# Conv-pair kernel: one quadrant of the first layer's product held as two bf16 parts

## The chip, the cores and the metric

The kernel runs on one core of a Trainium2 chip. The metric is the device time of one execution in microseconds (us); the median of several runs counts. TensorE multiplies and transposes (PE in the profile, its weight loads are PEld), VectorE is DVE, ScalarE is ACT, GpSimd is POOL, SyncE (SP) issues the transfers.

## The reference

Two layers work on x of shape 256 x 256 x 64, one after the other. Cut to what matters:

```python
def layer_0(z):                     # 256 x 256 positions, 64 channels
    z_norm = layer_norm(z, ln_w, ln_b)
    a = (z_norm @ W_ap + b_ap) * sigmoid(z_norm @ W_ag + b_ag) * mask
    b = (z_norm @ W_bp + b_bp) * sigmoid(z_norm @ W_bg + b_bg) * mask
    out = einsum('bikc,bkjc->bijc', a, b)       # one 256 x 256 x 256 product per channel
    return z + (out @ W_z + b_z)

def layer_1(x1):
    x = layer_norm(x1, ln1_w, ln1_b)
    left, right = sigmoid(x @ left1) * (x @ left2), sigmoid(x @ right1) * (x @ right2)
    p = layer_norm(einsum('nsre,nkre->nske', left, right), ln2_w, ln2_b)
    return x1 + (p @ out_w) * sigmoid(x @ gate)
```

## The kernel before

Each 256 x 256 plane is cut into four quadrants of 128 x 128 positions. A *step* `m` is eight columns of a quadrant (`COLS` = 8, 16 steps a quadrant), 128 x 8 x 64 words. Steps 0 to 63 (`z`) normalise the input, steps 64 to 127 (`x`) finish the first layer and normalise its result for the second, steps 128 to 191 (`p`) finish the second. Steps 96 to 111 are the third quadrant of the first layer's product, q = 2.

The product of a quadrant is *contraction* q: sixteen *units* of four channels each. `contract` (L1451, matmuls at L1468) makes a unit of eight f32 products into a PSUM bank. After two units ScalarE's `fill_quadrant` (L1028, copy at L1045) moves the group of eight channels into `quad`, and signals `quad_done`. In contractions 0, 1 and 2 VectorE has to multiply each unit's operand by the mask first: `mask_unit` (L1158, product at L1169), in the same order as the units; TensorE waits for `masked_v`.

An `x` step goes over the engines like this:

- TensorE `turn` (L1473, transposes at L1491): the eight columns of `quad` transposed, two columns at a time, into the PSUM tile `ps_t`.
- ScalarE `turn_out` (L967, L978): a copy of `ps_t` into `opair`, or, for odd steps from 97 on, into the memory of `masks`. ScalarE's `put_bias_of` (L965) puts the bias into the PSUM tile of the mix.
- TensorE `mix` (L1494, L1517): product with `W_z`, doubled on a block diagonal in `w_out` (the steps of the fourth quadrant use `w_pairs`), into `ps_w` or `ps_x`.
- VectorE `add` (L1260, L1263): the input x, loaded by SyncE's `load_x` (L654), plus the mix. Then `statistics` (L1197).
- GpSimd `root` (L847: `var` at L851, `rstd` at L853) and `centre` (L856, L872); VectorE `normalise` (L1279, L1283); `low` makes the low bf16 half of each word, on GpSimd for odd steps (L879), on VectorE for even ones (L1290).
- TensorE `turn_x` (L1522, L1528): eight bf16 transposes of `words`, high and low halves interleaved. ScalarE `xt_out` (L996) copies them to `xt`, SyncE `store_xt` (L708) stores two steps at once.

The order on every engine is one list of *ticks*, written out in `schedule()`. A tick has at most one unit and one new step, and `LAGS` says how many ticks after its own a step's stages come: for an `x` step turn 0, mix 1, add 2, statistics and root 3, centre and normalise 4, low 5, transposes of `words` 6; for the steps 94 and 95 centre comes at 4, normalise at 5 and 6, low at 6 and 7, the transposes at 7 and 8. An engine works its ticks off strictly in order. Steps 80 to 95 start in the ticks ahead of contraction 2 and end in its first ones; steps 96 to 111 start one per tick beside contraction 3, which has no masks.

SyncE issues transfers in the same list. In contraction 2 it also issues `restore` (L749), eight transfers of 1 MB that bring back the spilled operand, each after a group of the contraction, and near its end the four chunk loads for the next stage (`load_chunk`, L673, which waits for the `xt` stores of the quadrant before) and then the loads of x for steps 96 to 99.

## Time and profile before

| | us |
|---|---|
| median of 3 runs (lowest, highest) | 894.71 (892.49, 899.08) |
| the profiled execution: its time, its span | 895.35, 893.5 |
| busy in the span: PE, DVE, ACT, POOL | 787.1, 670.5, 591.9, 601.3 |
| contraction 2, contraction 3, from the timeline | 369.5 to 402.6, 402.6 to 458 |

The profile is of one execution. Its time stands beside its span; the difference lies around the kernel's instructions. Start times are counted from the span's start. Matmuls are pipelined: the duration of one is its latency, and the distance from start to start is what it costs in a stream. In the timeline, equal rows are merged: the second column is then the time from the first start to the last end. f32 products of 128 columns are two records each.

### The profile page before, as it was taken

The page shows a single profiled execution, that of the slowest core. Times are in us where ns is not written, and L with a number is a line of the kernel's source. Part 1 is how long each engine was busy: PE and PEld are TensorE (multiplying, and loading weights), DVE is VectorE, ACT ScalarE, POOL GpSimd, SP SyncE. Part 2 cuts the span into 40 slices and gives each one's busy share as a digit, 9 for nine tenths or more (in the row PEclk, how much of TensorE's full clock was granted, in tenths as well). Part 3 has the DMA queues.
Part 4 walks back from the last instruction along what each step waited for, and adds up shares of the span by engine and source line. Part 5 has one row for each costly group of instructions (what it writes and reads, how often), then busy time and mean ns, then how long its engine had stood idle before and what let it go on. Part 6 is the DMA issues. An engine that isn't in the chain of part 4 may idle for free.

```text
span 893.5 us, 25158 instructions
## 1 busy us (share of the span) xinstructions
PE 787.1 (88%) x9246; PEld 760.2 (85%) x9246; DVE 670.5 (75%) x1967; ACT 591.9 (66%) x816; POOL 601.3 (67%) x581
## 2 busy tenths in 40 slices
PE   3765767699899999999999999999999999899775
PEld 2655656699898999899998998999999999899775
DVE  6999998885799689974677887159924993277695
ACT  3999897477575378535677776368835883367674
POOL 6989996541799069924996666347933883289686
PEclk9999899899999999999999999999999999999999
DMA  4446664889997289599767789939952996957685
GB/s 133 117 119 192 204 198 153 283 291 352 289 353 244 78 245 349 154 310 353 222 189 223 235 273 326 335 120 325 325 177 79 307 310 213 319 193 228 220 270 181
DMA packets 154448, 211.89 MB, mean 237 GB/s; under 512 B 10712, under 2 KB 92888, under 8 KB 152280
## 3 DMA queue, kind: packets, MB, share of 16 engines
q1 hardware_dynamic: 153764, 210.21, 73.0%
q8 instruction: 75, 1.23, 0.6%
q14 instruction: 45, 0.37, 0.1%
q10 hardware_dynamic: 564, 0.08, 0.1%
HBM read 126.37 MB, written 83.89 MB: 235 GB/s over the span
## 4 chain that ended last, share of the span: by engine, by line
PE 42%; POOL 19%; DVE 13%; issue 12%; DMA 6%; ACT 6%; SPq 3%; POOLq 0%; DVEq 0%; ACTq 0%
PE bank L1468 16%; POOL rstd L853 7%; PE bank L1447 6%; PE ps_w L1517 6%; PE bank L1448 6%; POOL words L872 5%; DVE stats L1197 5%; DMA xin<-in_x_dram 4%; PE ps_t L1491 3%; POOL words L879 2%; DVE words L1283 2%; POOL xin L885 2%; DMA chunk<-xt 2%; PE ps_x L1528 1%; PE ps_x L1517 1%
## 5 line engine op out<-in xcount | busy, mean ns | idle before, releaser
L1468 PE MATMUL bank<-rhs,lhs 128*128 128x128 f32 x1536 | 225.8, 280 | 6.6 <-DVE lhs L1166 4.6
L1468 PEld LDWEIGHTS bank<-rhs,lhs 128*128 128x128 f32 x1536 | 199.1, 195 | 8.1 <-issue 6.4
L853 POOL TENSOR_TENSOR rstd<-var,minus_half 128x8 f32<-128x8 f32 x112 | 199.4, 1781 | 8.8
L851 POOL TENSOR_TENSOR var<-stats,c_eps 128x8 f32<-128x8 f32 x112 | 30.9, 276 | 186.8 <-DVE stats L1197 186.6
L879 POOL TENSOR_TENSOR words<-words 128x504 bf16<-128x504 f32 x96 | 103.8, 1081 | 52.3 <-DVE words L1283 51.3
L960 ACT ACTIVATE sig<-bank 128x512 f32<-128x512 f32 x192 | 114.7, 610 | 30.6 <-PE bank L1448 28.5
L872 POOL TENSOR_TENSOR words<-xin,stats 128x504 f32<-128x504 f32 x116 | 123.4, 1065 | 10.0 <-PE ps_x L1528 6.5
L996 ACT ACTIVATE xt<-ps_x 128x1024 bf16<-128x1024 bf16 x96 | 98.2, 1023 | 37.6 <-PE ps_x L1528 30.9
L1197 DVE BATCH_NORM_STATS2 stats<-xin 128x6 f32<-128x128 f32 x464 | 114.6, 283 | 7.0 <-DMA xin<-in_x_dram 6.6
L1528 PE MATMUL ps_x<-ident_b,words 128*128 128x128 bf16 x1024 | 81.3, 224 | 31.9 <-POOL words L879 31.0
L1283 DVE TENSOR_TENSOR words<-words,rstd 128x504 f32<-128x504 f32 (+1 forms) x112 | 77.9, 696 | 40.3 <-POOL words L872 38.9
L1517 PE MATMUL ps_w<-w_out,opair 128*128 128x128 f32 x704 | 97.7, 282 | 9.0 <-ACT opair L980 9.0
L1468 PE MATMUL bank<-rhs,quad 128*128 128x128 f32 x512 | 101.4, 280 | 0.9 <-DVE rhs L1140 0.9
L1528 PEld LDWEIGHTS ps_x<-ident_b,words 128*128 128x128 bf16 x1024 | 66.4, 101 | 40.2 <-POOL words L879 36.2
L1197 DVE BATCH_NORM_STATS2 stats<-lhs 128x6 f32<-128x128 f32 x192 | 44.9, 283 | 73.5 <-ACT lhs L1045 73.5
L1517 PEld LDWEIGHTS ps_w<-w_out,opair 128*128 128x128 f32 x704 | 86.3, 193 | 11.5 <-ACT opair L980 11.5
L1468 PEld LDWEIGHTS bank<-rhs,quad 128*128 128x128 f32 x512 | 78.4, 194 | 1.1 <-DVE rhs L1140 1.1
L885 POOL TENSOR_TENSOR xin<-xin,words 128x512 f32<-128x512 f32 x51 | 70.7, 1387 | 10.6 <-DVE words L1297 9.1
L1447 PE MATMUL bank<-w_rhs,chunk 128*128 128x128 bf16 x512 | 65.0, 223 | 13.6 <-ACT chunk L1007 12.0
L980 ACT ACTIVATE opair<-ps_t,ln 128x512 f32<-128x512 f32 x64 | 49.8, 778 | 39.0 <-PE ps_t L1491 38.2
L1146 DVE TENSOR_TENSOR rhs<-bank,sig 128x512 f32<-128x512 f32 x96 | 64.9, 677 | 12.6 <-ACT sig L960 12.4
L1447 PE MATMUL bank<-w_both,chunk 128*128 128x128 bf16 x512 | 67.8, 226 | 3.1 <-DVE quad L1146 1.2
(166 smaller groups left out, 2172.5 us busy)
## 6 DMA issues: line engine op xcount, KB each, us to landing
chunk<-xt SPq DMA_DIRECT2D x80, 512.0 KB, 4.9
xin<-in_x_dram SPq DMA_DIRECT2D x116, 256.0 KB, 4.0
xt<-xt SPq DMA_DIRECT2D x56, 512.0 KB, 5.3
x<-xin SPq DMA_DIRECT2D x52, 256.0 KB, 4.5
xin<-x SPq DMA_DIRECT2D x51, 256.0 KB, 5.2
out_dram<-xin SPq DMA_DIRECT2D x51, 256.0 KB, 4.6
spill<-lhs SPq DMA_DIRECT2D x8, 1024.0 KB, 5.7
chunk<-xcol SPq DMA_DIRECT2D x16, 512.0 KB, 5.0
```

Source lines behind the costliest of these rows:

```text
L853: g.tensor_tensor(rstd[:, m % 2], var[:, m % 2], minus_half[:, :], ALU.pow).then_inc(rooted, 1)
L872: g.tensor_tensor(centred_in(m)[:, :, lo:], src[:, :, lo:], stats[:, m % 4, :, 1:2].broadcast_to([P, COLS, C - lo]), ALU.subtract).then_in ...
L879: g.tensor_tensor(parts[:, n, :, 1:, 0], words[:, n, :, 1:], parts[:, n, :, 1:, 1], ALU.subtract).then_inc(low_p, 1)
L885: g.tensor_tensor(tile_of(m), tile_of(m), gt[:, m % 2], ALU.add).then_inc(summed, 1)
L960: a.activation(sig[:, s], v[:, 0:C, :], ACT.Sigmoid).then_inc(gated, 1)
L996: a.activation(dst.rearrange("p g j r -> p j g r"), ps_x[:, place_of_x(m)].rearrange("p j (g r) -> p j g r", r=GRP), ACT.Copy).then_inc(xt ...
L1197: last = v.bn_stats(stats[:, m % 4, c:c + 2, :].rearrange("p a s -> p (a s)"), src)
L1283: v.tensor_tensor(centred_in(m)[:, :, lo:], centred_in(m)[:, :, lo:], root_of(m).unsqueeze(2).broadcast_to([P, COLS, C - lo]), ALU.mult).t ...
L1447: mm(ps[:, n, :], x_vec, w[:, 0, :], start=True, stop=False)
L1468: last = mm(bank[:, n], operand_of(q // 4, "lhs", kh)[:, c, :], operand["rhs"][:, kh, c, :], start=kh == 0, stop=kh == HALVES - 1)
L1517: last = mm(mixed_in(m)[:, 2 * n:2 * n + 2, :], opair_of(m)[:, n, :], w[:, :], start=layer == 1, stop=True, skip_group_check=layer == 0)
L1528: last = nc.tensor.transpose(ps_x[:, place_of_x(m), n, :], parts[:, m % WORDS, n].rearrange("p c a -> p (c a)"), ident_b[:, :])
```

## The change

Quadrant 2 is held in place as two bf16 parts of each f32 word. Its high 16 bits are the first part as they stand; VectorE's new `split` computes word minus high part and writes it, as bf16, over the low 16 bits. It does that in eight instructions, one a group, two ticks after the group's last unit (the last one in the tick behind the contraction). Steps 96 to 111 then turn the parts (eight bf16 transposes in place of four f32 ones), ScalarE copies 1024 bf16 words instead of 512 f32 ones, and the mix multiplies each column's two parts by `W_z`, which is also held in two bf16 parts: sixteen bf16 products of 64 columns in place of four f32 products of 128. GpSimd makes these parts of `W_z` with three small instructions (`prepare_z`) in contraction 2.

```diff
+            def prepare_z(n):
+
+                if n == 0:
+                    pool.wait_ge(masked_v, 2 * UNITS)
+                    ins = g.tensor_tensor(raw_z, w_pairs[:, 0:C], w_pairs[:, C:2 * C], ALU.add)
+                else:
+                    pool.wait_ge(z_prepared, n)
+                    if n == 1:
+                        ins = g.tensor_copy(w_z[:, 0, :], raw_z)
+                    else:
+                        ins = g.tensor_tensor(w_z[:, 1, :], raw_z, w_z[:, 0, :], ALU.subtract)
+                ins.then_inc(z_prepared, 1)
...
+                unit = unit_at(t)
+                if unit and unit[0] == SPLIT_Q and 8 <= unit[1] < 11:
+                    prepare_z(unit[1] - 8)
...
-                if m < P_BASE:
+                if in_parts(m):
+                    a.activation(overs_of(m), ps_ov, ACT.Copy).then_inc(turned_out, 1)
+                elif m < P_BASE:
                     a.activation(opair_of(m), ps_t[:, :, :], ACT.Copy).then_inc(turned_out, 1)
...
+            def split(n):
+
+                dve.wait_ge(quad_done, after(GROUPS_C * SPLIT_Q + n))
+                cs = slice(CG * n, CG * (n + 1))
+                v.tensor_tensor(quad_parts[:, :, cs, 0], quadrant(SPLIT_Q)[:, :, cs], quad_parts[:, :, cs, 1],
+                                ALU.subtract).then_inc(split_v, 1)
...
+                past = unit_at(t - 2)
+                if past and past[0] == SPLIT_Q and past[1] % 2 and past[1] < UNITS - 1:
+                    split(past[1] // 2)
+                if unit_at(t - 1) == (SPLIT_Q, UNITS - 1):
+                    split(GROUPS_C - 1)
...
+                    if in_parts(m):
+                        pe.wait_ge(split_v, GROUPS_C)
+                        for n in range(COLS):
+                            last = nc.tensor.transpose(ps_ov[:, n, :], quad_parts[:, c0 + n].rearrange(
+                                "p c a -> p (c a)"), ident_b[:, :])
+                        last.then_inc(turned, 1)
+                        return
...
+                    if in_parts(m):
+                        pe.wait_ge(z_prepared, 3)
+                        for n in range(COLS):
+                            for part in range(2):
+                                last = mm(mixed_in(m)[:, n, :], overs_of(m)[:, n, :], w_z[:, part, :],
+                                          start=False, stop=part == 1, skip_group_check=True)
+                        last.then_inc(mixed, 1)
+                        return
```

On VectorE, in contraction 2 from mask 4 on, the order before. Here `rhs<-rhs,masks` is a `mask_unit`, `words<-words,rstd` a `normalise` (of step 94, then 95), `words<-words` the `low` of step 94, and `xin<-xin,ps_w` the `add` of step 96:

```order
942 L1169 TENSOR_TENSOR rhs<-rhs,masks 128x2x512 [waits masks_turned,made]
943 L1283 TENSOR_TENSOR words<-words,rstd 128x8x63 [waits rooted,centred_p]
944 L1169 TENSOR_TENSOR rhs<-rhs,masks 128x2x512 [waits masks_turned,made]
945 L1290 TENSOR_TENSOR words<-words 128x8x63 [waits normed]
946 L1169 TENSOR_TENSOR rhs<-rhs,masks 128x2x512 [waits masks_turned,made]
947 L1283 TENSOR_TENSOR words<-words,rstd 128x8x63 [waits rooted,centred_p]
948 L1169 TENSOR_TENSOR rhs<-rhs,masks 128x2x512 [waits masks_turned,made] x9
949 L1263 TENSOR_TENSOR xin<-xin,ps_w 128x512 [waits x_landed2,mixed]
```

And now, `quad<-quad` being a `split`:

```order
942 L1204 TENSOR_TENSOR rhs<-rhs,masks 128x2x512 [waits masks_turned,made]
943 L1211 TENSOR_TENSOR quad<-quad 128x128x8 [waits quad_done]
944 L1325 TENSOR_TENSOR words<-words,rstd 128x8x63 [waits rooted,centred_p]
945 L1204 TENSOR_TENSOR rhs<-rhs,masks 128x2x512 [waits masks_turned,made]
946 L1332 TENSOR_TENSOR words<-words 128x8x63 [waits normed]
947 L1204 TENSOR_TENSOR rhs<-rhs,masks 128x2x512 [waits masks_turned,made]
948 L1211 TENSOR_TENSOR quad<-quad 128x128x8 [waits quad_done]
949 L1325 TENSOR_TENSOR words<-words,rstd 128x8x63 [waits rooted,centred_p]
950 L1204 TENSOR_TENSOR rhs<-rhs,masks 128x2x512 [waits masks_turned,made] x2
951 L1211 TENSOR_TENSOR quad<-quad 128x128x8 [waits quad_done]
```

The first two splits stand ahead of the `normalise` of step 94 and of step 95; from there on a split follows every second mask, and each of them waits for ScalarE's fill of its group.

On TensorE, at the start of contraction 3: the turn of step 96, unit 1, the turn of step 97 and the mix of step 96, before:

```order
2481 L1491 MATMUL ps_t<-ident,quad 128x128 [waits quad_done,turned_out]
2482 L1491 MATMUL ps_t<-ident,quad 128x128 x3
2483 L1468 MATMUL bank<-rhs,lhs 128x128 x8
2484 L1491 MATMUL ps_t<-ident,quad 128x128 [waits quad_done,turned_out]
2485 L1491 MATMUL ps_t<-ident,quad 128x128 x3
2486 L1517 MATMUL ps_w<-w_out,opair 128x128 [waits biased,added,turned_out]
2487 L1517 MATMUL ps_w<-w_out,opair 128x128 x3
```

And now:

```order
2481 L1531 MATMUL ps_t<-ident_b,quad 128x128 [waits split_v,turned_out]
2482 L1531 MATMUL ps_t<-ident_b,quad 128x128 x7
2483 L1515 MATMUL bank<-rhs,lhs 128x128 x8
2484 L1531 MATMUL ps_t<-ident_b,quad 128x128 [waits split_v,turned_out]
2485 L1531 MATMUL ps_t<-ident_b,quad 128x128 x7
2486 L1571 MATMUL ps_w<-masks,opair 128x64 [waits biased,z_prepared,added,turned_out]
2487 L1571 MATMUL ps_w<-masks,opair 128x64 x15
```

The places are the same; the turns are eight instructions instead of four and wait for all eight splits, the mix is sixteen instead of four.

## Rows read from the trace of the kernel before

**Rows 1.** The chain that ended last, by line, 413 to 458 us

```profile
by line: POOL words L872 27.4%; issue 23.8%; POOL rstd L853 22.8%; POOL words L879 9.0%; DVE stats L1197 6.7%; DVE words L1290 6.6%; POOL var L851 3.4%; DVE words L1283 0.6%; POOLq L863 0.3%; POOLq L850 0.2%; DVEq L1262 0.1%
```

**Rows 2.** Windows: stretch, length, busy PE, PEld, DVE, ACT, POOL, clock, DMA, GB/s

```profile
420.00:458.00 38.00, 37.84 (x371) 36.65 (x370) 24.72 (x69) 26.53 (x38) 37.22 (x36) 1.00 0.73 219
```

**Rows 3.** Timeline of POOL: start, duration, line, names, idle before

```profile
412.99 0.21 POOL L851 TENSOR_TENSOR var<-stats,c_eps 128x8 f32<-128x8 f32 x1 [26.38 <-DVE stats L1197]
...
421.31 1.02 POOL L879 TENSOR_TENSOR words<-words 128x504 bf16<-128x504 f32 x1
...
428.73 1.03 POOL L879 TENSOR_TENSOR words<-words 128x504 bf16<-128x504 f32 x1
```

**Rows 4.** Timeline of PE in contraction 3: turn, mix, transposes of words

```profile
426.49 0.60 PE L1491 MATMUL ps_t<-ident,quad 128*128 128x128 f32 x4
426.92 1.06 PE L1517 MATMUL ps_w<-w_out,opair 128*128 128x128 f32 x8
428.00 0.62 PE L1528 MATMUL ps_x<-ident_b,words 128*128 128x128 bf16 x8
```

**Rows 5.** Timelines of DVE, PE and SP, and time to landing, step 96

```profile
411.14 0.69 DVE L1263 TENSOR_TENSOR xin<-xin,ps_w 128x512 f32<-128x512 f32 x1 [15.50 <-PE ps_x L1517]
...
406.96 1.06 PE L1517 MATMUL ps_w<-w_out,opair 128*128 128x128 f32 x8
...
399.94 1.12 SPq L654 DMA_DIRECT2D xin<-in_x_dram  x2
...
xin<-in_x_dram SPq DMA_DIRECT2D x1, 256.0 KB, 11.1
```

**Rows 6.** Timeline of SP, and a window (columns as in rows 2)

```profile
389.42 0.55 SPq L708 DMA_DIRECT2D xt<-xt  x1
396.68 1.75 SPq L673 DMA_DIRECT2D chunk<-xt  x4
...
390.00:395.00 5.00, 5.00 (x47) 5.00 (x46) 5.00 (x5) 1.33 (x2) 0.00 (x0) 1.00 0.96 283
```

**Rows 7.** Timelines of DVE, POOL, PEld and PE in contraction 2

```profile
377.37 1.25 DVE L1169 TENSOR_TENSOR rhs<-rhs,masks 128x1024 f32<-128x1024 f32 x1
379.55 0.69 DVE L1283 TENSOR_TENSOR words<-words,rstd 128x504 f32<-128x504 f32 x1 [0.93 <-POOL words L872]
...
383.91 0.67 DVE L1283 TENSOR_TENSOR words<-words,rstd 128x504 f32<-128x504 f32 x1
384.51 11.13 DVE L1169 TENSOR_TENSOR rhs<-rhs,masks 128x1024 f32<-128x1024 f32 x9
...
377.50 2.02 POOL L872 TENSOR_TENSOR words<-xin,stats 128x504 f32<-128x504 f32 x1
...
384.66 1.95 POOL L879 TENSOR_TENSOR words<-words 128x504 bf16<-128x504 f32 x1 [1.75 <-DVE words L1283]
...
384.04 3.65 PEld L1468 LDWEIGHTS bank<-rhs,lhs 128*128 128x128 f32 x32 [0.16 <-DVE rhs L1169]
...
387.72 0.61 PE L1528 MATMUL ps_x<-ident_b,words 128*128 128x128 bf16 x8
```

**Rows 8.** The gate product, sixteen records, and what follows; its weight loads (min/median/max ns)

```profile
601.33 0.19 PE L1542 MATMUL ps_x<-w_gate,masks 128*128 128x64 bf16 x1
...
601.80 0.80 PE L1517 MATMUL ps_w<-w_out,opair 128*128 128x128 f32 x5
...
L1542 PEld LDWEIGHTS ps_x<-w_gate,masks x8: 98/98/103, 601.3 to 601.7; 128*128 128x128 bf16 x8
```

**Rows 9.** Groups of 404 to 458 us: busy us, mean ns

```profile
L996 ACT ACTIVATE xt<-ps_x 128x1024 bf16<-128x1024 bf16 x10 | 10.2, 1024 | 3.5 <-PE ps_x L1528 3.5
```

**Rows 10.** Windows (columns as in rows 2)

```profile
130.00:134.00 4.00, 2.40 (x37) 2.12 (x34) 4.00 (x20) 3.36 (x5) 3.91 (x4) 1.00 0.55 177
...
366.00:370.00 4.00, 2.21 (x20) 1.90 (x19) 4.00 (x8) 2.03 (x3) 3.92 (x5) 0.94 0.47 134
370.00:374.00 4.00, 4.00 (x25) 4.00 (x25) 4.00 (x9) 0.60 (x1) 3.96 (x3) 0.63 0.17 66
```

More of the change, by code:

```diff
@@ L48 @@
              ("p", 1, 1), ("p", 1, 0), ("p", 0, 0), ("p", 0, 1)]
+SPLIT_STAGE, SPLIT_Q = 6, 2
 X_BASE, P_BASE, LAST_BASE, M_END = 4 * STEPS, 8 * STEPS, 11 * STEPS, 12 * STEPS
@@ L405, in triangle_layers @@
         quad_0 = quad[:, :, :].rearrange("p j c -> p (j c)")
+        quad_parts = quad_0.bitcast(BF16).rearrange("p (j c a) -> p j c a", c=C, a=2)
         def quadrant(q):
@@ L424, in triangle_layers @@
         mask_kj, mask_ki = masks[:, 0], masks[:, 1]
+        raw_z = masks[:, 1, 0, 0:C]
+        w_z = masks[:, 1, 1, 0:C].bitcast(BF16).rearrange("p (a c) -> p a c", c=C)
         xin = sb("xin", [P, RING, COLS, C])
@@ L435, in triangle_layers @@
         opair = sb("opair", [P, COLS // 2, P])
+        overs = opair[:, :, :].rearrange("p n k -> p (n k)").bitcast(BF16).rearrange("p (t k) -> p t k", k=P)
         stats = sb("stats", [P, 4, COLS, 3])
@@ L456, in triangle_layers @@
         ps_t = ctx.enter_context(nc.psum_tensor("ps_t", [P, COLS // 2, P], F32))
+        ps_ov = ps_t[:, :, :].rearrange("p n j -> p (n j)").bitcast(BF16).rearrange("p (t j) -> p t j", j=P)
         mask_table = ps_t[:, :, :].rearrange("p (kh op) j -> p kh op j", op=2)
@@ L498, in triangle_layers @@
         contracted, quad_done = sem("contracted"), sem("quad_done")
+        split_v, z_prepared = sem("split_v"), sem("z_prepared")
         turned, turned_out = sem("turned"), sem("turned_out")
@@ L581, in triangle_layers, with overs_of, in_parts @@
         opair_2 = masks[:, 0].rearrange("p h n -> p (h n)").rearrange("p (n k) -> p n k", k=P)
+        overs_2 = masks[:, 0].rearrange("p h n -> p (h n)").bitcast(BF16).rearrange("p (t k) -> p t k", k=P)
         def opair_of(m):
             return opair_2 if PAIRED <= m < P_BASE and m % 2 else opair[:, :, :]
+        def overs_of(m):
+            return overs_2 if PAIRED <= m and m % 2 else overs
+        def in_parts(m):
+            return m // STEPS == SPLIT_STAGE
         def pairs_of_buffers(m):
```

## Prediction

> **What bounds the kernel now.** I read the chain of work that ended last first, cut to the stretch of the changed steps. Those are the sixteen steps 96 to 111 (quadrant 2 of the first layer's product), which run beside contraction 3, from 404 to 458 us. From 413 us on the chain goes over GpSimd's `words`, `rstd` and `var` lines, with VectorE's steps between, and no TensorE line is in it [rows 1]. The busy time of the stretch looks otherwise: from 420 to 458 us TensorE is busy for 37.84 of 38 us. But GpSimd is too, for 37.22 us [rows 2]. The two timelines settle it. GpSimd's instructions follow each other without a gap and repeat every 428.73 - 421.31 = 7.42 us, two steps [rows 3]. TensorE fills the same period, yet waits some 0.2 us in it: the transposes of `words` stand at 428.00 us, where the work ahead of them (the mix from 426.92 us, eight records at 0.11 us) was through at 427.81 [rows 4]. So TensorE needs about 7.2 us of each 7.42, and GpSimd needs all of them. **GpSimd sets the pace of the changed steps, TensorE runs just behind it.**
>
> What starts that GpSimd sequence? Its first `var` stands at 412.99 us after 26.38 us of idling [rows 3]. It waits for the statistics, those for the first `add`, at 411.14 us. The waits view names a TensorE group there, but `add(96)` needs only mix 96, which TensorE began at 407 us and had ended at 408.0. Its other wait is the load of x for step 96. That was issued at 399.94 us and landed 11.1 us later, at 411.04 [rows 5]. **The sequence is started by a DMA.** SyncE issued the load behind four chunk loads that it could issue only from 396.68 us, when the last `xt` store, issued at 389.42 us, had landed [rows 6]. That store follows the transposes of step 95 at 387.72 us, and these follow `normalise(95)` and `low(95)`, at 383.91 us on VectorE and 384.66 us on GpSimd [rows 7]. Exactly there, in contraction 2, VectorE gets the new work.
>
> **The change part by part.**
>
> *The mix.* Before, a step's mix is four f32 products, 0.89 us from 426.92 to 427.81. After, it is sixteen bf16 products with 64 moving columns. The gate product of the second layer has this form: sixteen stand between 601.33 and 601.80 us, so 0.029 us each [rows 8]. The new mix takes 16 x 0.029 = 0.46 us, which frees 0.43 us a step, 16 x 0.43 = 6.9 us in all. The lower bound of the new price is this row, the upper bound the f32 mix it replaces (0.89). I take the row, as form, widths and type are the same. The Trainium skill speaks against it: "TensorE: Matmul & The Clock Gate", section "Back-to-back issue gap", gives about 81 ns for each product of a stream in which weight loads and products alternate, at 128 columns. By that the mix would take 16 x 81 = 1.3 us and cost 0.4 us a step instead of freeing 0.43. The gate rows at 29 ns do not agree for 64 columns.
>
> *The turn.* Four f32 transposes are a block of 0.60 us with its drain, eight bf16 ones, those of `words`, one of 0.62 us [rows 4]. Nothing changes.
>
> *What the 0.43 us buys.* TensorE's period falls from 7.2 to 6.4 us, GpSimd's stays 7.42, and TensorE waits longer for `low`. Worth: 0. In the next stage, from 458 us, the chain still has no TensorE line that would use it up to 540 us. What would be lost if the cover were not there is the first rival.
>
> *ScalarE.* Its copy of the turned block grows from 512 f32 words to 1024 bf16 ones. The nearest row is the copy of the same form for `xt`, 1.02 us [rows 9]. ScalarE is busy for 26.53 of 38 us, so idle for 2.2 us of each 7.42 [rows 2]; two such copies would fit in, even if the old ones had cost nothing, and the mix that waits for them is a tick away. Worth: 0.
>
> *GpSimd.* `prepare_z` adds three instructions of 64 words at ticks 8 to 10 of contraction 2. GpSimd is idle there, until 412.99 us. Worth: 0.
>
> *VectorE's eight splits.* Each is one subtraction of 1024 words with three operands in SBUF. The nearest row is the mask product of the same size: 1.25 us at 377.37, and nine in 11.13 us from 384.51, of which one waited some 0.9 us for GpSimd, so (11.13 - 0.9) / 9 = 1.14 us each [rows 7]. That is the lower bound. The upper one is `low` on GpSimd, with the same 16-bit halves: 1.02 us for 504 words [rows 3], so 2.1 us for 1024. I take 1.15, as engine and size are those of the mask. They cost nothing where VectorE runs ahead. It does so from 388 us on: before, it is through its masks at 384.51 + 11.13 = 395.6 us, while TensorE, at some 1.8 us a unit (two between 384.04 and 387.72), begins the ninth of its sixteen at 388.2, ends the last at 402.6 and turns step 96 one unit later, at 404.3. But the first two splits lie ahead of `normalise(94)` and `normalise(95)`. Step by step:
>
> - Mask 4 starts at 377.37 us and ends at 378.6. GpSimd's `centre(94)`, begun at 377.50, takes 2.02 us, where an operation of its size takes 1.02 [rows 3], so it stood still while the mask ran, and got its turn between two instructions of VectorE [rows 7].
> - Split 0 comes after mask 4, lets `centre` finish (379.5) and ends at 380.65. `normalise(94)` starts there and not at 379.55: 1.1 us late. So are `rstd` and `centre` of step 95 on GpSimd, and mask 6, which ends at 385.15 instead of 383.98.
> - TensorE's weight loads already wait 0.16 us for mask 6 until 384.04 us [rows 7], so contraction 2 stands until 385.2.
> - Split 1 follows mask 6. `normalise(95)` starts at 386.3 (383.91 before), mask 7 ends at 388.05 (385.65), `low(95)` at 389.0 (386.6). TensorE, through with unit 6 at 387.0, waits until 388.1, runs unit 7 to 389.9 and the transposes of step 95 until 390.35: 2.2 us late.
> - From there VectorE does two masks and a split in 3 x 1.15 = 3.45 us, TensorE two units in some 3.6 us; the lag stays near 2.5 us. The last split waits for ScalarE's fill of group 7, ends near 407.3 us, and turn 96 stands at 407.4 instead of 404.3. Mix 96 is ready at 410.5 us.
>
> So the step 95 store leaves at 391.5 us, 2.1 us late. Does x 96 land later too? The DMA engines were busy without pause until 395 us (a share of 0.96 from 390 to 395, at 283 GB/s) [rows 6]. If they still have a backlog when the delayed transfers arrive, nothing is lost; if not, all of 2.1 us. The delayed ones are this store (0.5 MB) and restore 3 (1 MB), whose turn comes with the end of unit 7. Their 1.5 MB at 283 GB/s are 5.3 us, so the work ahead of them ran out at about 390 us, just when restore 3 now comes. A new transfer needs a time to get going, so most of the delay goes through. I take 1.5 us, between 0 and 2.2. x lands at 412.5 us, mix 96 is there by then, and the whole GpSimd sequence moves by 1.5 us. Nothing in it can take that back, as it has no gap.
>
> **Sum**: gain of TensorE 0, loss 1.5 us. The profiled execution took 895.35 us (span 893.5), so 896.85; it lies 0.64 us above the median of the three runs, 894.71. Against the median: **896.2 us**. A measurement of this kernel tells about 1% (8.9 us) from no change, and this is far below.
>
> **The rivals.**
>
> 1. *TensorE does set the pace.* For it: it is busy for 37.84 of 38 us. Against: the idle ahead of its transposes, and GpSimd without any. Then 6.9 us come back, less the 1.5: 894.7 - 5.4 = 889.3 us. Chance 0.08.
> 2. *The DMA backlog hides the delay.* Load of x as before: 894.7 us. Chance 0.20.
> 3. *TensorE's clock falls.* The granted clock fell to half once before in this contraction: between 366 and 370 us TensorE was busy for 2.21 of 4 us, and from 370 to 374 the grant was 0.63 in the mean, so for most of it 1.2 GHz instead of 2.4 [rows 10]. My two stalls at 384.0 and 387.0 us leave 1.8 busy of 4.0 us. Against: from 130 to 134 us it was busy for 2.40 of 4 us, and kept the whole clock. Price (1 - 0.63) x 4 = 1.5 us more in units 7 and 8, so also in the store: 897.7 us. Chance 0.18.
> 4. *The split is dear*, 2.1 us by its upper bound. VectorE then needs 2 x 1.15 + 2.1 = 4.4 us for two units against 3.6; over six such pairs that is 4.8 us, so mix 96 is ready at 415.3 us and no longer before x, and the sequence starts 4.2 us late: 894.7 + 4.2 = 898.9 us. It decides from 1.6 us a split on. Against: on GpSimd `low` costs what `centre` does, so the halves add nothing there. Chance 0.07.
> 5. *The small products are dear*: a weight load of this form lasts 98 ns [rows 8]; if nothing overlaps, the mix takes 16 x 0.098 = 1.57 us, 0.68 more than now, and a step of TensorE 3.6 + 0.68 = 4.3 us against GpSimd's 3.71. It decides as soon as a mix grows by more than 0.1 us. Price 16 x 0.58 = 9.3 us, and the 1.5: 905.5 us. The gate rows speak against it. Chance 0.03. (The figure of the Trainium skill's page named above would lead to this rival's result, with 0.4 us a mix.)
>
> **How the numbers follow.** Forecast 0.44 (895.5 to 897.5 us), the five rivals 0.56 together. The range takes in rivals 2 and 3, 4, a part of 1, and the spread that the runs of before show (892.49 to 899.08): 891.5 to 901.0 us. Faster by over 1% needs more than TensorE's whole gain: 0.01. Slower by over 1% is rival 5, and 0.01 for an excess of 4: 0.04. Within 1%: 0.95.
>
> **What would show it.** Sixteen products of a mix in 0.46 us; a GpSimd sequence with the same 7.42 us period and no gap, started 1.5 us later; TensorE waiting some 0.5 us a step ahead of the transposes of `words`; VectorE's split at 1.15 us; the transposes of step 95 two us late. Wrong if the period of the steps shrinks, if x of step 96 lands at the old distance from the start, or if the splits are longer than 1.6 us.

## The result, and the profile after

The changed kernel takes **899.41 us** in the median of 20 runs (893.99 to 902.54), the kernel before 896.44 us in 20 runs beside it (892.49 to 899.08). The ratio is 1.0035, 95% interval 1.0021 to 1.0049: 3.1 us slower by the ratio (3.0 by the two medians), and within 1%. The profiled execution of the changed kernel has a span of 897.5 us.

First the stretch of the changed steps, which the forecast said would keep its pace. The chain that ended last by line (419 to 458 us), the window as in [rows 2], and GpSimd's timeline as in [rows 3]:

```profile
by line: POOL rstd L883 28.9%; POOL words L902 25.7%; issue 23.9%; POOL words L909 8.9%; POOL var L881 4.1%; DVE stats L1239 4.0%; DVE words L1332 3.8%; DVE words L1325 0.3%; POOLq L893 0.3%; POOLq L880 0.1%; DVEq L1304 0.1%
...
420.00:458.00 38.00, 35.99 (x524) 35.51 (x524) 26.31 (x71) 30.79 (x39) 37.17 (x36) 1.00 0.70 215
...
419.12 0.21 POOL L881 TENSOR_TENSOR var<-stats,c_eps 128x8 f32<-128x8 f32 x1 [23.55 <-DVE stats L1239]
...
434.79 1.03 POOL L909 TENSOR_TENSOR words<-words 128x504 bf16<-128x504 f32 x1
...
442.21 1.03 POOL L909 TENSOR_TENSOR words<-words 128x504 bf16<-128x504 f32 x1
```

The chain is GpSimd's again, its period 442.21 - 434.79 = 7.42 us as in [rows 3], and TensorE now has idle time. But the sequence starts at 419.12 us, where it started at 412.99. This execution was 0.96 us behind that of before at 364 us already, so the stretch between costs **5.2 us**, not 1.5. The turn, the mix and the transposes of `words` on TensorE, as in [rows 4]:

```profile
427.27 0.61 PE L1531 MATMUL ps_t<-ident_b,quad 128*128 128x128 bf16 x8
427.72 0.63 PE L1571 MATMUL ps_w<-masks,opair 128*128 128x64 bf16 x16
428.19 0.61 PE L1590 MATMUL ps_x<-ident_b,words 128*128 128x128 bf16 x8
```

The mix takes 428.19 - 427.72 = 0.47 us start to start, half of the 0.89 of before, and the eight bf16 transposes what four f32 ones took.

Now contraction 2, where VectorE got the splits (L1211). VectorE, then GpSimd, then TensorE, the places of [rows 7]:

```profile
378.33 1.25 DVE L1204 TENSOR_TENSOR rhs<-rhs,masks 128x1024 f32<-128x1024 f32 x1
379.51 2.23 DVE L1211 TENSOR_TENSOR quad<-quad 128x1024 bf16<-128x1024 f32 x1
381.62 0.68 DVE L1325 TENSOR_TENSOR words<-words,rstd 128x504 f32<-128x504 f32 x1
...
385.96 1.39 DVE L1211 TENSOR_TENSOR quad<-quad 128x1024 bf16<-128x1024 f32 x1
387.20 0.72 DVE L1325 TENSOR_TENSOR words<-words,rstd 128x504 f32<-128x504 f32 x1
387.79 2.40 DVE L1204 TENSOR_TENSOR rhs<-rhs,masks 128x1024 f32<-128x1024 f32 x2
390.06 1.42 DVE L1211 TENSOR_TENSOR quad<-quad 128x1024 bf16<-128x1024 f32 x1
391.30 2.41 DVE L1204 TENSOR_TENSOR rhs<-rhs,masks 128x1024 f32<-128x1024 f32 x2
397.29 1.38 DVE L1211 TENSOR_TENSOR quad<-quad 128x1024 bf16<-128x1024 f32 x1 [3.58 <-ACT quad L1080]
...
388.00 6.61 POOL L909 TENSOR_TENSOR words<-words 128x504 bf16<-128x504 f32 x1 [3.04 <-DVE words L1325]
...
389.11 2.05 PE L1515 MATMUL bank<-rhs,lhs 128*128 128x128 f32 x16 [0.96 <-DVE rhs L1204]
394.66 0.62 PE L1590 MATMUL ps_x<-ident_b,words 128*128 128x128 bf16 x8 [3.50 <-POOL words L909]
```

`low(95)` took 1.95 us before; here it lasts **6.61 us**, from 388.00 to 394.61. VectorE runs five instructions without a gap meanwhile, until 391.30 + 2.41 = 393.71; only then, when VectorE waits for ScalarE's fill, does the product come through. TensorE stands for 3.50 us for it, and its transposes of step 95 are at 394.66 us, against 387.72. What followed, as windows and on SyncE and VectorE:

```profile
392.00:395.00 3.00, 0.34 (x6) 0.34 (x7) 1.71 (x2) 0.00 (x0) 2.94 (x3) 1.00 0.78 199
395.00:396.00 1.00, 1.00 (x10) 1.00 (x8) 0.00 (x0) 0.68 (x1) 0.49 (x2) 0.68 1.06 426
396.00:398.00 2.00, 2.00 (x12) 2.00 (x11) 0.71 (x1) 1.25 (x2) 0.00 (x0) 0.50 0.26 79
398.00:400.00 2.00, 2.00 (x16) 2.00 (x16) 2.00 (x3) 0.00 (x0) 0.00 (x0) 0.81 0.73 204
...
396.37 0.56 SPq L725 DMA_DIRECT2D xt<-xt  x1
399.94 1.75 SPq L690 DMA_DIRECT2D chunk<-xt  x4
404.76 1.02 SPq L671 DMA_DIRECT2D xin<-in_x_dram  x2
...
417.27 0.69 DVE L1305 TENSOR_TENSOR xin<-xin,ps_w 128x512 f32<-128x512 f32 x1 [3.54 <-PE ps_w L1571]
```

After TensorE's 0.34 busy us of 3, its grant fell to 0.50, that is 1.2 GHz. By the mean grants TensorE's work lost 0.32 + 1.00 + 0.38 = 1.7 us between 395 and 400 us. The store, the chunk loads and the loads of x all left late (before: 389.42, 396.68, 399.94 us, [rows 5, 6]), and at last `add(96)` at 417.27 us waited for TensorE's mix, which began at 416.60 us, not for x as in [rows 5].

### The profile page after: what moved, and what is told of

Its sections match the earlier page's. It is cut to its first block, busy times and chain, and to the rows that moved or that the text cites. A ratio compares the mean times of both kernels' runs of the same rounds, so it can differ in the third digit from the quotient of the medians.

```text
span 897.5 us, 25569 instructions
## 1 busy us (share of the span) xinstructions
PE 779.7 (87%) x9438; PEld 752.8 (84%) x9438; DVE 680.8 (76%) x1975; ACT 597.6 (67%) x816; POOL 604.4 (67%) x584
## 4 chain that ended last, share of the span: by engine, by line
PE 40%; POOL 19%; DVE 12%; issue 12%; ACT 7%; DMA 6%; SPq 3%; POOLq 0%; DVEq 0%; ACTq 0%
PE bank L1515 13%; POOL rstd L883 7%; PE bank L1494 6%; PE bank L1495 6%; PE ps_w L1579 6%; POOL words L902 5%; DVE stats L1239 4%; PE ps_t L1545 3%; POOL words L909 3%; POOL xin L915 2%; DVE words L1325 2%; DMA chunk<-xt 2%; PE ps_x L1590 2%; DMA xin<-in_x_dram 1%; ACT chunk L1042 1%
## 5 line engine op out<-in xcount | busy, mean ns | idle before, releaser
L909 POOL TENSOR_TENSOR words<-words 128x504 bf16<-128x504 f32 x96 | 108.1, 1126 | 53.6 <-DVE words L1325 52.9
L902 POOL TENSOR_TENSOR words<-xin,stats 128x504 f32<-128x504 f32 x116 | 123.4, 1064 | 10.9 <-PE ps_x L1590 6.5
L1579 PE MATMUL ps_w<-w_out,opair 128*128 128x128 f32 x640 | 89.5, 283 | 9.6 <-ACT opair L1015 9.4
L1579 PEld LDWEIGHTS ps_w<-w_out,opair 128*128 128x128 f32 x640 | 78.6, 193 | 12.1 <-ACT opair L1015 12.0
```

Source lines behind the costliest of these rows:

```text
L902: g.tensor_tensor(centred_in(m)[:, :, lo:], src[:, :, lo:], stats[:, m % 4, :, 1:2].broadcast_to([P, COLS, C - lo]), ALU.subtract).then_in ...
L909: g.tensor_tensor(parts[:, n, :, 1:, 0], words[:, n, :, 1:], parts[:, n, :, 1:, 1], ALU.subtract).then_inc(low_p, 1)
L1579: last = mm(mixed_in(m)[:, 2 * n:2 * n + 2, :], opair_of(m)[:, n, :], w[:, :], start=layer == 1, stop=True, skip_group_check=layer == 0)
```

## The experiments

Each kernel ran 6 to 12 times, in turns with the kernel before, whose median was 895.93 to 896.13 us (the first row is the result above). "Shift" is how much later than before (412.99 us) the first `var` of step 96 starts in the profiled execution, less the lag that this execution had at 364 us: the price of the disputed stretch by itself. "At step 112" is the same for the transposes of `words` of step 112, the first behind the sixteen steps (482.28 us before): the price of both stretches.

| kernel | median us | ratio (95%) | longest GpSimd op, 376 to 406 us | shift us | at step 112, us |
|---|---|---|---|---|---|
| the change | 899.41 | 1.0035 (1.0021 to 1.0049) | low(95) 6.61 | +5.2 | +5.1 |
| the change again | 898.60 | 1.0031 (1.0005 to 1.0057) | var 6.07, cast 14.27 | +4.5 | +4.5 |
| splits only | 898.23 | 1.0026 (1.0000 to 1.0051) | var 6.08, cast 3.52 | +5.3 | +3.6 |
| mask 8 waits for low(95) | 897.01 | 1.0022 (0.9997 to 1.0047) | subtraction of z 14.36 | +1.5 | +0.7 |
| splits 0 and 1 in place | 897.76 | 1.0013 (0.9999 to 1.0028) | var 6.07 | +4.7 | +4.3 |
| split 0 in place | 896.92 | 1.0011 (0.9993 to 1.0029) | var 4.80 | +3.3 | +3.1 |
| split 1 in place | 903.12 | 1.0086 (1.0058 to 1.0113) | low(95) 13.49 | +10.9 | +10.2 |
| all splits last | 893.34 | 0.9987 (0.9964 to 1.0010) | 2.02 | +0.3 | +0.3 |
| before, low moved | 892.82 | 0.9968 (0.9951 to 0.9986) | 2.02 | +1.1 | -1.5 |
| before, x early | 891.35 | 0.9948 (0.9928 to 0.9968) | 2.02 | -3.1 | -3.3 |
| before, low moved, x early | 892.89 | 0.9972 (0.9949 to 0.9995) | 1.97 | -3.1 | -0.9 |
| change, splits last, low moved | 890.25 | 0.9939 (0.9917 to 0.9960) | 2.02 | +2.4 | -3.4 |
| the same, x early | 888.74 | 0.9908 (0.9884 to 0.9933) | 2.02 | -1.6 | -6.1 |

The last column orders the kernels nearly as the ratios do. In all rows but one the difference in time by the ratio lies 1.2 to 3.1 us below it, also where nothing was lost; the exception is the kernel in which mask 8 waits (+0.7 against +2.0).

**1. All splits last.** Splits 0 to 5 follow mask 15, splits 6 and 7 come a tick later.

```diff
-                past = unit_at(t - 2)
-                if past and past[0] == SPLIT_Q and past[1] % 2 and past[1] < UNITS - 1:
-                    split(past[1] // 2)
+                if unit and unit[0] == SPLIT_Q:
+                    for n in {15: (0, 1, 2, 3, 4, 5)}.get(unit[1], ()):
+                        split(n)
                 if unit_at(t - 1) == (SPLIT_Q, UNITS - 1):
-                    split(GROUPS_C - 1)
+                    for n in (6, 7):
+                        split(n)
```

> All eight splits are moved behind VectorE's masks (six after mask 15, two in the next tick); turn, copy and mix stay in parts. Theory (the loss is the delay of step 95's normalise and low in contraction 2, which the xt store, the loads of x and so GpSimd's sequence follow; the cheaper mix is worth nothing, as GpSimd sets the pace of contraction 3): GpSimd's low of step 95 takes 2 us as before instead of 6.6, TensorE's stall of 3.5 us ahead of the transposes of step 95 is gone, the first var of contraction 3 stands within 1 us of its old place, the period of two steps stays 7.42 us. Time: that of before, ratio 0.999 to 1.001. Rival A (the loss lies in the steps in parts themselves, their copies of 1024 words or the wait for all splits): the ratio stays at 1.003 to 1.004. Rival B (TensorE sets the pace, and its gain was only covered by the loss): 0.993.

GpSimd's `low(95)`, VectorE's eight splits, and the wait of `add(96)`:

```profile
384.17 1.95 POOL L909 TENSOR_TENSOR words<-words 128x504 bf16<-128x504 f32 x1 [1.75 <-DVE words L1325]
...
395.33 10.25 DVE L1211 TENSOR_TENSOR quad<-quad 128x1024 bf16<-128x1024 f32 x8
410.91 0.69 DVE L1305 TENSOR_TENSOR xin<-xin,ps_w 128x512 f32<-128x512 f32 x1 [5.32 <-DMA xin<-in_x_dram]
```

With the splits out of the masks, contraction 2 runs as before and x is the last wait again. The whole loss is gone, and this kernel has the cheap mix (0.47 us) for nothing: its transposes of `words` stand at 427.78 and, two steps on, at 435.20 us, 7.42 apart as before. That fits both halves of the forecast, the worth of 0 and the place of the loss; by the interval a gain of up to 3 us is not excluded. One split costs 10.25 / 8 = 1.28 us.

**2. Mask 8 waits for `low(95)`**, so that GpSimd can run while VectorE stands; the rest is the change.

```diff
+                if (q, u) == (SPLIT_Q, 8):
+                    dve.wait_ge(*low_by(X_BASE + 2 * STEPS - 1))
```

> The changed kernel with one wait more: VectorE issues mask 8 only after GpSimd's low of step 95 is done. Theory (GpSimd's low of step 95 lasted 6.6 us because VectorE ran five instructions with two inputs in SBUF without a gap beside it, and GpSimd got the memory port only after them): low of step 95 takes about 1.2 + 1.0 us, the transposes of step 95 come 3 to 4 us earlier than in the changed kernel, TensorE keeps its clock behind them, and 3 to 4 of the 5 us between the two profiles' starts of GpSimd's sequence are back: ratio 1.000 to 1.002. Rival (low was long for a reason of its own, such as its queue or its operands): it stays at 6 us, VectorE now stands still for it, and the kernel is slower than the changed one, ratio 1.004 to 1.008.

GpSimd, and the wait of `add(96)`:

```profile
387.22 1.95 POOL L909 TENSOR_TENSOR words<-words 128x504 bf16<-128x504 f32 x1 [3.04 <-DVE words L1327]
...
390.71 14.36 POOL L862 TENSOR_TENSOR masks<-masks 128x64 bf16<-128x64 f32 x1
...
412.84 0.69 DVE L1307 TENSOR_TENSOR xin<-xin,ps_w 128x512 f32<-128x512 f32 x1 [4.60 <-DMA xin<-in_x_dram]
```

The product takes 1.95 us again, the transposes of step 95 start at 390.22 us, and x lands at 412.8: a shift of 1.5 us, the forecast's chain link by link. So starvation, a GpSimd instruction kept waiting through a series of VectorE instructions, is what the forecast lacked in this stretch. The 14.36 us of a 64-word subtraction is the same mechanism on an instruction that nobody waits for before 410 us. The ratio is 1.0022, just above the expected 1.000 to 1.002, and its interval overlaps with the change's: the runs do not separate the two, only the traces do.

**3. Splits 0 and 1 in place**, the others last; later **split 0 alone** and **split 1 alone**. The edit is that of experiment 1 with another table (`{3: (0,), 5: (1,), 15: (2, 3, 4, 5)}`, `{3: (0,), 15: (1, 2, 3, 4, 5)}`, `{5: (1,), 15: (0, 2, 3, 4, 5)}`).

> The changed kernel with only splits 0 and 1 in their places of the change (ticks 3 and 5 of quadrant 2, between two masks); splits 2 to 5 come after mask 15, 6 and 7 a tick later. Before it we know: all splits last gives 0.9987 of the kernel before, the change 1.0035. Theory 'starvation': splits 0 and 1, with no mask free of a neighbour between low(94) and low(95), alone keep GpSimd's low product of step 95 out of the shared memory port; the low product takes over 4 us, turn_x(95) starts at about 394, first variance product of step 96 later than before by 3 us or more, ratio 1.002 to 1.005, about 898.5 us. Rival 'the six later splits between masks cost': low(95) takes 1.95 us, turn_x(95) within 2.5 us of the kernel before, ratio 1.000 to 1.001.

> Only split 0 stands between two masks (tick 3 of quadrant 2), splits 1 to 5 after mask 15, 6 and 7 a tick later. So far: all last 0.9987, splits 0 and 1 in place 1.0013. In that kernel and in the one with splits and old products a 0.2 us variance product of GpSimd that was issued while split 0 ran took 6.1 us, until VectorE's first idle moment. Theory 'split 0 starts the starvation': the same product again takes over 3 us here (VectorE's next gap comes after mask 6, some 1.3 us sooner than with split 1), the turn of step 95 starts at 388.5 to 392, ratio 1.000 to 1.001. Rival 'it takes both splits': every GpSimd operation between 376 and 396 us under 2.3 us, ratio 0.999.

> Only split 1 stands between two masks (tick 5 of quadrant 2), the others as in the kernel before this one in the list. Theory 'split 0 starts the starvation': no GpSimd operation over 2.3 us between 376 and 396 us; the normalising of step 95 comes 1.3 us later by split 1 itself, turn_x(95) at about 388.6, ratio 1.000 (about 896). Rival 'any split within VectorE's series starves': GpSimd's low product of step 95, or another operation there, takes over 4 us, ratio 1.001 to 1.004.

With splits 0 and 1, VectorE and GpSimd:

```profile
378.65 2.23 DVE L1211 TENSOR_TENSOR quad<-quad 128x1024 bf16<-128x1024 f32 x1
...
384.23 1.41 DVE L1211 TENSOR_TENSOR quad<-quad 128x1024 bf16<-128x1024 f32 x1
388.42 0.68 DVE L1325 TENSOR_TENSOR words<-words,rstd 128x504 f32<-128x504 f32 x1 [2.78 <-POOL words L902]
...
379.59 6.07 POOL L881 TENSOR_TENSOR var<-stats,c_eps 128x8 f32<-128x8 f32 x1
...
389.18 1.95 POOL L909 TENSOR_TENSOR words<-words 128x504 bf16<-128x504 f32 x1 [0.80 <-DVE words L1325]
```

Here `low(95)` is quick and the victim is the `var` of eight words ahead of it, which takes 0.20 us elsewhere. It ends at 385.66 us, VectorE's gap-free series at 384.23 + 1.41 = 385.64. The theory named the wrong victim, yet the shift of 4.7 us is nearly the same; the ratio, 1.0013, is under the 1.002 to 1.005 that it expected, and its interval (0.9999 to 1.0028) holds the rival's figures too, so it is the trace that decides. With split 0 alone the same `var` takes 4.80 us, over the 3 us expected:

```profile
379.61 4.80 POOL L881 TENSOR_TENSOR var<-stats,c_eps 128x8 f32<-128x8 f32 x1
```

It ends at 384.41 us, VectorE's series (mask 6, 383.13 + 1.22) at 384.35. Split 1 alone was expected to be nearly harmless, by the rival to cost up to 1.004, and was the worst of all, 1.0086. VectorE, GpSimd, TensorE:

```profile
384.35 10.31 DVE L1204 TENSOR_TENSOR rhs<-rhs,masks 128x1024 f32<-128x1024 f32 x9
394.57 2.58 DVE L1211 TENSOR_TENSOR quad<-quad 128x1024 bf16<-128x1024 f32 x2
...
384.52 13.49 POOL L909 TENSOR_TENSOR words<-words 128x504 bf16<-128x504 f32 x1 [3.04 <-DVE words L1325]
...
398.06 1.03 PE L1591 MATMUL ps_x<-ident_b,words 128*128 128x128 bf16 x8 [10.38 <-POOL words L909]
```

`low(95)` stood through nine masks and two splits, and ended 0.86 us after the last of them (397.15). The nine masks took 10.31 us, 1.15 each with nothing let in between; in [rows 7] the same nine took 11.13 and let `low(95)` in after the first. So "split 0 starts it" is refuted: either split does, and which GpSimd instruction is hit differs.

**4. Splits only.** The turns and products are those of before, on words whose lower half holds the second part, so the mixed words differ from the reference.

```diff
-                if in_parts(m):
+                if False:
                     a.activation(overs_of(m), ps_ov, ACT.Copy).then_inc(turned_out, 1)
...
+                    if False:
                         for n in range(COLS):
                             last = nc.tensor.transpose(ps_ov[:, n, :], quad_parts[:, c0 + n].rearrange(
...
-                    if in_parts(m):
-                        pe.wait_ge(z_prepared, 3)
+                    if False:
```

> The changed kernel with its eight splits and the three small GpSimd operations on z where the change has them, but with the turns, ScalarE's copies and the mix products of steps 96 to 111 as in the kernel before, on the 32-bit words (whose lower half now holds the second part, so the mixed words differ from the reference). It tells the price of the splits from the gain of the cheaper products. Theory 'GpSimd sets the pace in steps 96 to 111, the cheaper products are worth nothing': ratio as in the change, 1.0035, within 0.0015 (about 899.5 us). Rival 'the products gave back part of it': the ratio is higher by up to the 6.9 us that the forecast counted for TensorE, 1.006 to 1.011.

1.0026 against 1.0035 and 1.0031: by the runs the cheap products are worth nothing beside the splits, as forecast. The trace shows more. The chain that ended last, 418 to 458 us:

```profile
by line: PE bank L1515 53.7%; PE ps_w L1579 13.4%; PE ps_t L1546 12.0%; PE ps_x L1579 11.2%; PE ps_x L1590 10.1%
```

It is all TensorE's, at 3.62 us a step (transposes of `words` at 426.67, 430.28 and 433.90 us), faster than the 3.71 of the kernel before and of the change. So from a shift of 5.3 us only 3.6 are left at step 112.

**5. The change again.**

> The changed kernel, unaltered, a second time: a second profile of it and a second comparison. Theory 'the starvation of step 95's low product is what the change costs and comes in every execution': low product over 4 us again, turn_x(95) near 394, ratio 1.0035 within 0.0015. Rival 'the starved operation was a chance of one execution': low product 1.95 us in this profile, with the turn of step 95 at 389 to 390, and the ratio as before all the same, so that the price stood elsewhere.

```profile
378.91 6.07 POOL L881 TENSOR_TENSOR var<-stats,c_eps 128x8 f32<-128x8 f32 x1
...
388.50 1.94 POOL L909 TENSOR_TENSOR words<-words 128x504 bf16<-128x504 f32 x1 [0.80 <-DVE words L1325]
...
391.76 14.27 POOL L860 CAST masks<-masks 128x64 bf16<-128x64 f32 x1
...
391.50 0.61 PE L1590 MATMUL ps_x<-ident_b,words 128*128 128x128 bf16 x8
```

Between the two theories: the ratio is there again, the starvation too, but on another instruction. Both profiled executions of one kernel keep GpSimd waiting for 5 to 6 us in this stretch, once at `low(95)`, once at the `var` before it. In this second one the granted clock stayed at 1.00 from 384 to 412 us, and the shift was 4.5 us all the same: the fall of the clock is not what the loss needs.

**6. The other engines' share: `low` moved, x early.** In the kernel before, and in the change with splits last, the `low` of steps 97, 99 to 111 goes to VectorE (first diff); and SyncE issues the loads of x for steps 96 to 99 at tick 8 of quadrant 2, ahead of the store and chunk loads of step 95 (second).

```diff
-    return m < X_BASE and (m<48 or m%2==1) or X_BASE <= m < P_BASE and (m % 2 == 1 or m >= X_BASE + 3 * STEPS)
+    return m < X_BASE and (m<48 or m%2==1) or X_BASE <= m < P_BASE and (
+        m % 2 == 1 and not X_BASE + 2 * STEPS <= m < X_BASE + 3 * STEPS or m >= X_BASE + 3 * STEPS)
```

```diff
-    _ahead = next(t for t, tick in enumerate(TICKS) if tick[3] == (_q, UNITS - 4))
+    _ahead = next(t for t, tick in enumerate(TICKS) if tick[3] == (_q, UNITS - (8 if _q == 2 else 4)))
```

> The kernel before, with the low step of the odd steps 97 to 111 moved from GpSimd to VectorE. That takes 1.0 us from GpSimd's 7.42 us for two steps. Theory (GpSimd sets the pace of contraction 3 and TensorE is 0.2 us behind it): TensorE becomes the bound at 7.2 us, so eight periods give 1.6 us, ratio 0.998. Rival (TensorE sets the pace already): nothing, 1.000. Rival (VectorE becomes the bound, or the next stage takes the gain back): 1.000 or above.

> Both together: the low steps of 97 to 111 on VectorE, the splits behind the masks, turn, copy and mix in parts. Theory: GpSimd needs 6.4 us for two steps, TensorE now 6.4 us as well, so eight periods of 7.42 give 8 us, of which 6 to 8 reach the end: ratio 0.991 to 0.994, the fastest of the four. The difference to the same move in the kernel before, some 5 to 6 us, is the cheaper mix's worth once GpSimd is out of the way. Rival (the cheaper mix is worth nothing in any case): the same as the move alone, 0.998.

> The kernel before with one number changed: SP issues the loads of x for steps 96 to 99 four ticks earlier (tick 8 of quadrant 2), ahead of the store of the turned x of step 95 and of that step's chunk loads, which no longer stand in front of them. Theory, the forecast's own chain: in the kernel before the landing of x at 411.0 us is what the add of step 96 waits for, and nothing in TensorE's work holds it, as the mix products of step 96 end near 408; so the first GpSimd product of step 96 moves from 413.0 to about 410 and the time falls by 3 us, ratio 0.9966. Rival: the chunk loads of steps 97 to 99, now behind four x loads, come later and cost what is won; ratio 0.999 to 1.001.

> The kernel before (no splits, no parts) with the low products of odd steps 97 to 111 on VectorE and the early loads of x for steps 96 to 99: the best version without its two-part words, which had 0.9908. It tells what the change is worth once GpSimd no longer sets the pace in steps 96 to 111. Theory 'then TensorE does, and the cheaper products pay': TensorE is full in 420 to 458 us here, about 3.7 us a step against 3.2, ratio 0.9925 to 0.9945. Rival 'they are hidden still': 0.991 or lower.

> All that paid, in one: the words of steps 96 to 111 held in two parts with the splits behind mask 15, the low products of the odd steps 97 to 111 on VectorE instead of GpSimd (0.9939 so far), and the loads of x for steps 96 to 99 four ticks earlier. Theory: the landing of x, which the add of step 96 still waited 7.4 us for, goes; turns of step 96 start at 405.7 behind the splits, so the add of step 96 can come at about 409 to 410 and the first variance product 2 us earlier; ratio 0.991 to 0.992, about 888.3 us. Rival: the late loads are hidden by the queue anyway, or TensorE and ScalarE, near 35 of 38 us busy, hold it: 0.9939 as before.

The kernel before with x early, its SyncE and the first `add`:

```profile
387.63 1.02 SPq L654 DMA_DIRECT2D xin<-in_x_dram  x2
...
407.11 0.69 DVE L1263 TENSOR_TENSOR xin<-xin,ps_w 128x512 f32<-128x512 f32 x1 [12.41 <-PE ps_w L1517]
```

`add(96)` stands 4.0 us earlier than at 411.14 [rows 5], 3.1 of them by the shift, and the median falls by 4.8 us, more than the 3 expected. That the first `add` waited for a DMA is shown. The loads of x, issued at 387.63 instead of 399.94 us, no longer bind it; TensorE's mix does. But the early start is not by itself the gain: with this execution's lead of 0.93 us at 364 us taken off, `add(98)` stands at 414.27 us (before 414.36), and the transposes of step 96 are 0.3 us early. The 3.3 us of the last column come in the steps behind, which take 3.62 us each, not 3.71. The chain that ended last from 413 to 458 us, and GpSimd's `rstd` from 430 to 458 us (shortest, median, longest in ns), in the kernel before and then in this one:

```profile
by line: PE bank L1468 48.8%; PE ps_x L1517 11.9%; PE ps_t L1491 11.7%; PE ps_w L1517 10.7%; PE ps_x L1528 9.9%; issue 5.4%; ACT ps_x L965 1.3%; ACT lhs L1045 0.6%; ACT xt L996 0.6%; ACT masks L978 0.1%
```

```profile
L853 POOL TENSOR_TENSOR rstd<-var,minus_half x8: 1970/1973/1977, 431.0 to 456.5; 128x8 f32<-128x8 f32 x8
...
L853 POOL TENSOR_TENSOR rstd<-var,minus_half x8: 1637/1877/2118, 430.8 to 456.4; 128x8 f32<-128x8 f32 x8
```

The same eight words take 1.64 us or up to 2.12, so GpSimd's 7.42 us for two steps was not a fixed need: here it does them in TensorE's 7.23. What sets which of the two paces a kernel falls into, no run varied by itself.

`low` moved alone, in the kernel before, gives 0.9968 (0.9951 to 0.9986); 0.998 was expected, and "TensorE sets the pace already" (1.000) is out. The steps take 3.62 us here too.

The steps' pace, in the best kernel and in the same without the two-part words, from 420 to 458 us; then the best kernel's TensorE:

```profile
420.00:458.00 38.00, 37.16 (x552) 36.82 (x551) 31.46 (x82) 33.33 (x43) 35.54 (x35) 1.00 0.77 248
```

```profile
420.00:458.00 38.00, 37.20 (x369) 36.70 (x368) 30.85 (x73) 26.82 (x38) 34.06 (x32) 1.00 0.74 230
```

```profile
431.53 0.61 PE L1592 MATMUL ps_x<-ident_b,words 128*128 128x128 bf16 x8
...
434.73 0.61 PE L1592 MATMUL ps_x<-ident_b,words 128*128 128x128 bf16 x8
```

In the best kernel a step takes 3.20 us, where it took 3.71 (7.42 / 2) before and 3.62 in the same without two-part words, and GpSimd has idle time. TensorE is as busy in both, but in the one it gets through with 0.42 us less a step. The ratio is 0.9908 (0.9884 to 0.9933) against 0.9972 (0.9949 to 0.9995): the two-part words, worth nothing in the change as it stands, are worth about 4 to 6 us once GpSimd is relieved and x is early. With x late they are worth 2.6 us (890.25 against 892.82), where 5 to 6 were expected. For the kernel without them, moving `low` adds nothing to x early (0.9948 alone, intervals overlapping): with x early alone TensorE was busy for all 38 us of the stretch already. Why both together are rather slower at step 112 (-0.9 against -3.3 us) is open; the wait of `add(100)` for x is no reason, as it is 1.12 us with `low` moved and 1.64 without. The expectation (0.9925 to 0.9945) was too good for it. Splits last, `low` moved and x early together make the best kernel, 888.74 us, 0.9% under the kernel before, as its expectation had it.

## Why the prediction was right, and what it missed

The forecast was 896.2 us in a range of 891.5 to 901.0; 899.41 came. The sign, the class (within 1%) and the mechanism held, the size of the loss was too small: +1.5 forecast, +3.1 measured.

- *What bounds the kernel.* Right for the two kernels of the forecast: GpSimd's sequence with a period of 7.42 us, in both. Experiment 1 shows it, and in experiment 6 taking `low` from GpSimd alone saves time. But the forecast took the 7.42 us as GpSimd's need, and it is not: with splits only and with x early the same work keeps TensorE's period of 7.23 us, the `rstd` being shorter at times. So TensorE comes 0.2 us behind, and a shift of the start need not arrive whole (5.3 us became 3.6 with splits only).
- *The sequence is started by x's landing, not by TensorE.* Right for the first `add` of the kernel before (x early: shift -3.1). In the changed kernel TensorE was so late that its mix came last.
- *Mix 0.46 us, worth 0.* Right on both counts. At about 29 ns a product (0.47 us for sixteen), the price of [rows 8] held for the changed mix; the 81 ns at 128 columns of the Trainium skill's "TensorE: Matmul & The Clock Gate", section "Back-to-back issue gap", did not show at 64. Rivals 1 and 5 are out.
- *A split 1.15 us.* It was 1.24 to 1.28 from start to start, with records of 1.38 to 1.42. The lag on two splits grew by 0.2 to 0.3 us. Rival 4 is out.
- *The delay of `low(95)` and the transposes, 2.2 us.* **This is the step that failed.** I let GpSimd take its turn behind one VectorE instruction, as [rows 7] show it, and it did not get one: 6.61 us. The transposes came at 394.66 instead of 387.72 us, 6.0 us later once the early lag of 0.96 is taken off, not 2.2. In the second execution the `var` ahead of it was held instead (6.07 us), and the transposes were 4.4 us late. Where GpSimd was let in (experiment 2), the transposes were 2.3 us late and the shift was 1.5 us, my figures; the 1.5 had been a choice between 0 and 2.2, so that it fits so well is in part luck.
- *Rival 3, the clock.* I gave it 0.18 for two small stalls; it occurred, but after a stall of 3.5 us that I had not foreseen, and it cost about 1.7 us of the 5.2. In experiment 2, at the small stalls that I had meant, the grant stayed at 1.00 from 384 to 396 us, and in the change again it stayed at 1.00 too, at a shift of 4.5 us.
- *Rival 2, a DMA backlog hides the delay.* Out: in experiment 2 the store left 2.5 us late (391.92 us, before 389.42) and x landed 1.7 us late, with that execution's early lag of 0.2 in both.
- *Nothing takes the loss back.* Open. At step 112 5.1 and 4.5 us of it are there, against 3.1 and 2.8 us by the ratios. But the same 1 to 3 us lie between the two columns of nearly every kernel, also of those that lost nothing, so the one profiled execution of before may have been quick in this stretch. In the profiled pair the lag behind before is 6.0 to 6.6 us up to 781 us and 2.6 at 791, since there the execution of before lost time on a transfer and its clock (granted 0.75 from 780 to 785 us). Whether this later stage takes back part of any lag or only varies from run to run is open.

Also open is what decides whether GpSimd is let in between two VectorE instructions. It was, behind the first of nine masks, in the kernel before and with all splits last. In every kernel with an early split some instruction was not, but others were: with splits 0 and 1 in place `low(95)` took 1.95 us, and the three small instructions on `W_z` 1.11 to 1.30 each beside nine masks without a gap. In two executions of one kernel different instructions were hit. No run varied this alone.

## What to carry to other kernels

An instruction with two SBUF operands, put into a gap-free VectorE series, has a second price: GpSimd's small instructions beside the series may wait until VectorE first stands still, so cost the series and not the instruction, and look for who waits on GpSimd. Put such work behind the last instruction on which GpSimd depends, as the splits last here. And a saving on an engine that runs just behind the pacemaker can pay later: here it did once the pacemaker was relieved. Last, a pacemaker's period read from one trace can hold waits for other engines; look at the spread of its instructions' durations before taking it as a floor.

## What the hardware showed that I had not expected

GpSimd's `var` of eight words lasted 6.07 us instead of 0.20, its `low` 6.61 and 13.49 instead of 1.95, a 64-word subtraction 14.36 us. Every one ended within 0.9 us of the moment at which VectorE's series first had a gap, and no kernel without an early split had one over 2.02 us there. The Trainium skill's "SBUF — State Buffer", section "🔬 SBUF: two separate sides", says that VectorE (with two SBUF inputs) and GpSimd take a shared pair of ports as an exclusive lock, for the whole instruction, and that the loser blocks. The trace agrees for one instruction: split 0 took 2.23 us while `centre` ended, where splits take 1.28. It goes further for several: the loser stayed out over up to eleven VectorE instructions (13.49 us). No run had the same series with one SBUF input, so that the ports are the cause is the page's reason and is not shown here.
